# A LoRA-adapted linear layer and an int8 FFN: other opening loads and folds, and the FFN weights' transposes moved behind tile 4's product

### Which function is being tuned?

```python
def cond(x, w, W_base, b_base, As, Bs):        # x 16 x 512 x 512 float32, w 16 x 8
    out = einsum('btc,oc->bto', x, W_base) + b_base
    h = einsum('btc,erc->bter', x, As)         # 8 experts of rank 16
    lora = einsum('bter,eor,be->bto', h, Bs, w)
    return out + lora * (32.0 / 16)

def ffn(lhs, rhs):                             # rhs 512 x 512
    lhs_scale = max(max(abs(lhs), axis=2), 1e-12) / 127
    rhs_scale = max(max(abs(rhs), axis=0), 1e-12) / 127
    q_lhs, q_rhs = int8(clip(round(lhs / lhs_scale))), int8(clip(round(rhs / rhs_scale)))
    return int32(q_lhs @ q_rhs) * lhs_scale * rhs_scale

return x + ffn(cond(x, cond_8, W_base, b_base, As, Bs), ffn_rhs)
```

### What was edited?

- The load of A, B and the coefficients becomes two loads, A with the coefficients ahead of B. Base-weight chunks 0 and 1 come as one load ahead of the first token tiles, chunks 2 and 3 as one behind them.
- VectorE instead of ScalarE makes the high part of B. GpSimd instead of VectorE makes the low part of the first batch's A.
- The first batch's folds go in the order 0, 2, 1, 3. The matmul with the identity is left out; VectorE adds base weights to chunks 0, 2 and 3 behind their folds, and ScalarE copies those of chunk 1 ahead of its fold.
- In batch 1, TensorE does tile 4's product ahead of the 16 FFN transposes. The two take-overs of the FFN weights move into the steps of tile 4 on ScalarE and VectorE, and ScalarE's list for the first batches is put in another order.

The diff without the declarations and the host's layout of the inputs:

```diff
@@ -166,14 +167,12 @@
                 src = x_t_first[lo:hi].rearrange("t p (k c) -> p t k c", k=KC)
                 sp.dma_start(xt[:, 0, lo:hi], src).then_inc(xt_first_in[i], 16)
 
-            def load_weights(i, lo, hi):
-                sp.dma_start(w_base[:, lo:hi], w_base_t[lo:hi].rearrange("k p o -> p k o")).then_inc(w_in[i], 16)
-
-            sp.dma_start(lora_sb[:], lora).then_inc(lora_in, 16)
+            sp.dma_start(a_cond[:], lora_a).then_inc(a_in, 16)
+            sp.dma_start(b_raw[:], lora_b).then_inc(b_in, 16)
+            sp.dma_start(w_base[:, 0:2].rearrange("p k o -> p (k o)"), w_base_01).then_inc(w_in[0], 16)
             for i in range(2):
-                load_weights(i, i, i + 1)
                 load_first_tiles(i, i, i + 1)
-            load_weights(2, 2, KC)
+            sp.dma_start(w_base[:, 2:KC].rearrange("p k o -> p (k o)"), w_base_23).then_inc(w_in[1], 16)
             sp.dma_start(bias_all[:], bias).then_inc(bias_in, 16)
             load_first_tiles(2, 2, NT)
             for h in range(2):
@@ -237,9 +236,9 @@
             def fold(f, s, k):
 
                 if isinstance(f, int) and f < 2 * KC:
-                    pe.wait_ge(first_w_seed_set, f - KC + 1)
+                    pe.wait_ge(first_w_seed_set, f - KC + 2)
                 else:
-                    wait(pe, w_seed_set, f - 2 * KC + 2)
+                    wait(pe, w_seed_set, f - 2 * KC + 1)
                 ps = w_ps[k % 2]
                 nc.tensor.matmul(ps[:], a_chunk(a_hi, s, k), b_hi[:], start=False, stop=False,
                                  skip_group_check=True)
@@ -250,7 +249,7 @@
 
             def first_fold_hi(k):
                 seeded = k == 1
-                nc.tensor.matmul(first_w_ps[k][:], a_chunk(a_hi, 0, k), b_hi[:], start=(k > 1), stop=False,
+                nc.tensor.matmul(first_w_ps[k][:], a_chunk(a_hi, 0, k), b_hi[:], start=not seeded, stop=False,
                                  skip_group_check=seeded)
                 pe.wait_ge(b_lo_set, 1)
                 nc.tensor.matmul(first_w_ps[k][:], a_chunk(a_hi, 0, k), b_lo[:], start=False, stop=False,
@@ -337,19 +336,17 @@
             for ps in (*w_ps, *y_ps, *z_ps, *z_ps):
                 nc.tensor.matmul(ps[:], warm[:], warm[:].unsqueeze(1).to_broadcast([P, O // P, P]),
                                  start=True, stop=True).then_inc(warmed, 1)
-            pe.wait_ge(ident_set, 1)
-            pe.wait_ge(w_in[0], 16)
-            nc.tensor.matmul(first_w_ps[0][:], ident[:], w_base[:, 0], start=True, stop=False)
             pe.wait_ge(a_hi_set, 1)
             pe.wait_ge(b_hi_set, 1)
             first_fold_hi(0)
             first_fold_lo(0)
-            pe.wait_ge(w_seed_set, 1)
+            first_fold_hi(2)
+            first_fold_lo(2)
+            pe.wait_ge(first_w_seed_set, 1)
             first_fold_hi(1)
             first_fold_lo(1)
-            for k in range(2, KC):
-                first_fold_hi(k)
-                first_fold_lo(k)
+            first_fold_hi(3)
+            first_fold_lo(3)
             first_product_chunk(0, 0)
             first_product_chunk(0, 1)
             first_product_chunk(1, 0)
@@ -365,10 +362,10 @@
                     for t in range(NT):
                         j = NT * b + t
                         n = NT * s + t
+                        if first and 2 <= n <= NT:
+                            product(j, b, s, t)
                         if first and n == NT:
                             ffn_weights()
-                        if first and 2 <= n <= NT:
-                            product(j, b, s, t)
                         if first and n == NT - 1:
                             ffn_scales_spread()
                         if folds and t == 0:
@@ -415,8 +412,10 @@
 
             def weights_hi(f, s, k):
 
-                if isinstance(f, int) and 2 <= f < KC:
-                    act.wait_ge(w_eff_set, f - 1)
+                if isinstance(f, int) and f < KC and f != 1:
+                    act.wait_ge(w_eff_set, max(f, 1))
+                elif isinstance(f, int) and f == 1:
+                    act.wait_ge(folded, 3)
                 else:
                     wait(act, folded, f + 1)
                 if k == 0:
@@ -448,8 +447,11 @@
 
             def first_seed_w(f, k):
 
-                act.wait_ge(w_lo_set, f - 3 if f < KC + 2 else f - 1)
-                act.wait_ge(w_in[min(k, 2)], 16)
+                if f < KC:
+                    act.wait_ge(warmed, 2)
+                else:
+                    act.wait_ge(w_lo_set, f - 3 if f < KC + 2 else f - 1)
+                act.wait_ge(w_in[k // 2], 16)
                 nc.scalar.copy(w_ps[k % 2][:], w_base[:, k]).then_inc(first_w_seed_set, 1)
 
             def integers(j, t):
@@ -482,13 +484,12 @@
                 act.wait_ge(f_spread, 1)
                 nc.scalar.copy(f_scale[:], z_ps[0][:]).then_inc(f_scale_set, 1)
 
-            act.wait_ge(lora_in, 16)
-            nc.scalar.copy(b_hi[:], b_raw).then_inc(b_hi_set, 1)
             gated_a_hi(0, 0)
+            first_seed_w(1, 1)
             first_tokens_hi(0)
             weights_hi(0, 0, 0)
+            weights_hi(1, 0, 1)
             first_tokens_hi(1)
-            weights_hi(1, 0, 1)
             gated_a_hi(1, 1)
             for k in range(2, KC):
                 weights_hi(k, 0, k)
@@ -509,19 +510,18 @@
                 first_seed_w(NT + 2, 2)
                 seed_y(3, 3)
                 integers(0, 0)
+                first_seed_w(NT + 3, 3)
+                weights_hi(NT + 2, 1, 2)
                 seed_y(NT, 0)
                 tokens_hi(0, 1, 0)
-                first_seed_w(NT + 3, 3)
+                quantize(1, 1)
                 quantize_ffn_weights(0)
-                weights_hi(NT + 2, 1, 2)
-                quantize_ffn_weights(1)
-                quantize(1, 1)
-                take_ffn_scales()
                 weights_hi(NT + 3, 1, 3)
                 integers(1, 1)
+                take_ffn_scales()
+                quantize_ffn_weights(1)
                 seed_y(NT + 1, 1)
                 tokens_hi(0, 1, 1)
-                take_ffn_weights()
                 quantize(2, 2)
                 tokens_hi(0, 1, 2)
                 integers(2, 2)
@@ -538,6 +538,13 @@
                         j = NT * b + t
                         n = NT * s + t
                         quantize(j - 1, (n - 1) % PT)
+                        if first and n == NT:
+                            integers(j - 1, (t - 1) % NT)
+                            seed_y(j + 3, (t - 1) % NT)
+                            tokens_hi(i + s, 1 - s, t)
+                            take_ffn_weights()
+                            weights_hi(j + NT, 1 - s, t)
+                            continue
                         if not (last and s == 1):
                             weights_hi(j + NT, 1 - s, t)
                         if not (last and n > NT):
@@ -563,14 +570,14 @@
                                         ALU.mult, ALU.mult).then_inc(a_gated_set, 1)
 
             def weights(f, k):
-                dve.wait_ge(folded, f + 1)
-                dve.wait_ge(w_in[2], 16)
+                dve.wait_ge(folded, (1, 3, 2, 4)[f])
+                dve.wait_ge(w_in[k // 2], 16)
                 ps = w_bank(f, k)
                 nc.vector.tensor_tensor(ps[:], ps[:], w_base[:, k], ALU.add).then_inc(w_eff_set, 1)
 
             def seed_w(f, k):
 
-                wait(dve, w_lo_set, 0 if isinstance(f, int) and f < KC else f - 1)
+                wait(dve, w_lo_set, f - 1)
                 nc.vector.tensor_copy(w_ps[k % 2][:], w_base[:, k]).then_inc(w_seed_set, 1)
 
             def weights_lo(f, s, k):
@@ -615,17 +622,19 @@
                 dve.wait_ge(f_step_set, 1)
                 nc.vector.reciprocal(f_inv[:], f_step[:]).then_inc(f_inv_set, 1)
 
+            def take_ffn_weights():
+                dve.wait_ge(f_transposed, 1)
+                nc.vector.tensor_scalar_add(f_q[:, 2:4].rearrange("p k n -> p (k n)"),
+                                            z_ps[1][:].bitcast(i16), -Q_OFF).then_inc(f_q_set, 1)
+
             nc.vector.memset(warm[:], 1.0).then_inc(warm_set, 1)
-            dve.wait_ge(lora_in, 16)
+            dve.wait_ge(a_in, 16)
             gate_a(0, 0)
+            dve.wait_ge(b_in, 16)
+            nc.vector.tensor_copy(b_hi[:], b_raw[:]).then_inc(b_hi_set, 1)
             dve.wait_ge(b_hi_set, 1)
-            nc.vector.tensor_tensor(b_lo[:], b_raw, b_hi[:].bitcast(fp32), ALU.subtract).then_inc(b_lo_set, 1)
-            dve.wait_ge(a_hi_set, 1)
-            nc.vector.tensor_tensor(a_lo[:, 0], a_gated[:, 0], a_hi[:, 0].bitcast(fp32), ALU.subtract
-                                    ).then_inc(a_lo_set, 1)
-            dve.wait_ge(warmed, 2)
-            dve.wait_ge(w_in[1], 16)
-            seed_w(1, 1)
+            nc.vector.tensor_tensor(b_lo[:], b_raw[:], b_hi[:].bitcast(fp32), ALU.subtract).then_inc(b_lo_set, 1)
+            weights(0, 0)
             gate_a(1, 1)
```

(29 more changed lines are left out.)

### Where does the old version spend its time?

One profiled execution on the slowest core, in us unless ns is written; L12 is line 12 of the kernel. 1 busy time (PEld: TensorE's weight loads), 2 busy tenths in 40 slices (PEclk: granted clock), 3 DMA queues, 4 the chain that ended last, 5 costly groups with the idle time before them and its releaser, 6 DMA issues.

```text
span 290.6 us, 4556 instructions
## 1 busy us (share of the span) xinstructions
PE 283.1 (97%) x1258; PEld 206.7 (71%) x1258; DVE 205.8 (71%) x411; ACT 193.1 (66%) x346; POOL 180.6 (62%) x149
## 2 busy tenths in 40 slices
PE   8999999999999999999999999999999999999993
PEld 3786777777777777777777777777777777787761
DVE  3886679767677876867777676877767687665456
ACT  4889986667577576658657666766756766665430
POOL 1572586666857657675765766566585665666353
PEclk9999999999999999999999999999999999999998
DMA  7994255978857494765839567593866749445584
GB/s 237 416 417 88 56 164 131 283 184 262 210 201 251 126 310 159 243 190 201 288 108 297 191 206 217 170 319 113 259 223 189 235 142 320 133 122 192 158 296 156
DMA packets 44938, 61.48 MB, mean 212 GB/s; under 512 B 34944, under 2 KB 35200, under 8 KB 40960
## 3 DMA queue, kind: packets, MB, share of 16 engines
q1 hardware_dynamic: 44928, 61.36, 66.3%
HBM read 36.45 MB, written 16.78 MB: 183 GB/s over the span
## 4 chain that ended last, share of the span: by engine, by line
PE 95%; DMA 2%; DVE 1%; SPq 0%; issue 0%; DVEq 0%
PE y_ps L267 20%; PE y_ps L269 20%; PE y_ps L270 20%; PE z_ps L312 18%; PE w_ps L246 5%; PE w_ps L244 5%; PE w_ps L248 5%; DMA w_base<-w_base_t_dram 2%; PE w_ps L394 1%; DVE z_last L685 1%; DVE out_sb L695 0%; PE z_ps L324 0%; PE z_ps L331 0%; DVE w_ps L574 0%; PE w_ps L253 0%
## 5 line engine op out<-in xcount | busy, mean ns | idle before, releaser
L715 POOL TENSOR_TENSOR xt_lo<-xt,xt_hi 128x512 fp32r<-128x512 f32 x64 | 82.0, 1283 | 94.8 <-ACT xt_hi L434 86.7
L267 PE MATMUL y_ps<-w_hi,xt_hi 128*128 128x512 f32 x256 | 100.4, 392 | 0.0
L269 PE MATMUL y_ps<-w_lo,xt_hi 128*128 128x512 f32 x256 | 99.7, 390 | 0.0
L270 PE MATMUL y_ps<-w_hi,xt_lo 128*128 128x512 f32 x256 | 99.6, 389 | 0.0
L439 ACT ACTIVATE q<-y_ps,y_inv 128x512 f32<-128x512 f32 x64 | 44.0, 688 | 64.8 <-DVE y_inv L594 64.8
L724 POOL TENSOR_TENSOR out_sb<-z,x_res 128x512 f32<-128x512 f32 x62 | 80.0, 1293 | 8.1 <-DVE z L601 8.1
L588 DVE TENSOR_REDUCE y_max<-y_ps 128x1 f32<-128x512 f32 x64 | 44.2, 690 | 53.0 <-PE y_ps L270 53.0
L312 PE MATMUL z_ps<-f_q,q_t 128*128 128x512 bf16 x244 | 58.0, 380 | 0.0
L267 PEld LDWEIGHTS y_ps<-w_hi,xt_hi 128*128 128x128 f32 x256 | 48.1, 188 | 10.6
L269 PEld LDWEIGHTS y_ps<-w_lo,xt_hi 128*128 128x128 f32 x256 | 48.2, 188 | 10.3
L270 PEld LDWEIGHTS y_ps<-w_hi,xt_lo 128*128 128x128 f32 x256 | 48.1, 188 | 10.2
(11 more groups left out here) (70 smaller groups left out, 151.4 us busy)
## 6 DMA issues: line engine op xcount, KB each, us to landing
x_res<-x_in_dram SPq DMA_DIRECT2D x16, 1024.0 KB, 6.1
xt<-x_t_dram SPq DMA_DIRECT2D x15, 1024.0 KB, 5.0
out_dram<-out_sb SPq DMA_DIRECT2D x30, 512.0 KB, 3.2
f_raw<-ffn_w_dram SPq DMA_DIRECT2D x2, 512.0 KB, 8.0
q_t<-q_int SPq DMA_TRANSPOSE x62, 2.6
out_dram<-out_sb SPq DMA_DIRECT2D x3, 256.0 KB, 2.0
lora_sb<-lora_dram SPq DMA_DIRECT2D x1, 520.0 KB, 3.4
w_base<-w_base_t_dram SPq DMA_DIRECT2D x2, 256.0 KB, 4.3
```

What stands on the lines that cost most here:

```text
L267: nc.tensor.matmul(ps[:], hi, w_hi[:, s, k], start=(k == 0 and not seeded), stop=False, skip_group_check=seeded)
L269: nc.tensor.matmul(ps[:], hi, w_lo[:, s, k], start=False, stop=False, skip_group_check=seeded)
L270: return nc.tensor.matmul(ps[:], lo, w_hi[:, s, k], start=False, stop=(k == KC - 1), skip_group_check=seeded)
L715: nc.gpsimd.tensor_tensor(xt_lo[:, s, t], xt[:, s, t], xt_hi[:, s, t].bitcast(fp32), ALU.subtract).then_inc(xt_lo_set, 1)
```

### How long did it take before?

| | before |
|---|---|
| median of 3 runs | 292.5 us (292.42 to 292.52) |
| profiled execution | 292.31 us, of which the span is 290.6 us |
| granted TensorE clock, mean | 0.996 |
| TensorE (PE) busy | 283.1 us, 97% of the span |
| VectorE (DVE) / ScalarE (ACT) / GpSimd (POOL) busy | 71% / 66% / 62% |
| chain that ended last | PE 95%, DMA 2%, DVE 1% |

### What happened to the run time?

New time over old: 1.0263, so slower.

The changed kernel took 300.14 us (median of 6 runs, 299.39 to 300.73), the kernel before 292.46 us beside it (291.97 to 293.44). The ratio is 1.0263, with a 95% interval of 1.0252 to 1.0274: slower by 7.7 us, where 296.1 us and at most 298.4 us were forecast. The profiled execution took 300.45 us, with a span of 298.7 us.

What follows compares the result with a forecast made beforehand. TensorE, busy for 97% of the span, was taken to bound the kernel. The sum was 292.5 - 0.9 (opening) + 4.45 (late take-over), about 296.1 us, between 294.8 and 298.4, with a 0.89 chance of slower.

Steps and rivals of the forecast that it cites:

- ScalarE's late take-over of the FFN weights: Ahead of batch 1's integer product: it starts 9.65 us after the last fold instead of about 5.2, costing 4.45 us.
- the opening: Before the first product: folding chunks 0 and 2 first and dropping the identity product starts it 0.9 us earlier.
- the fall of TensorE's clock: After TensorE's long idle time: first matmuls at half pace could add up to 2 us more, outside the sum.
- The 0.61 us: TensorE's wait ahead of the FFN transposes for ScalarE's copy of the FFN scales: 0.61 us, now covered by tile 4's product.

### Why was the prediction wrong?

The direction was right, the time wasn't: 296.1 us were forecast, at most 298.4, and 300.14 us were measured, against 292.46 us before. The main cost, ScalarE's late take-over of the FFN weights, was forecast at 4.45 us and came to 4.60 us. Two other terms of the sum failed: the opening, put at 0.9 us won, lost 0.98 us in the profile (0.2 to 0.9 us as the only change), and the fall of TensorE's clock, left out, cost 2.2 us.

**The main cause was foreseen and sized rightly.** TensorE can't start the first integer product before ScalarE has taken over its half of the transposed FFN weights, and the change puts that take-over behind tile 3's quantization and batch 2's first token split. The forecast was that the product would start 9.65 us after batch 1's last fold; it started 9.78 us after it (35.49 against 25.71), and 5.18 us after it before the change (29.89 against 24.71). That is 4.60 us, against 4.45 forecast, and TensorE's idle time ahead of it was 5.41 us. With the take-over put back behind tile 5's token split, the kernel took 294.64 us instead of 300.14; with the split of weight chunk 8, which the change had delayed in the same way, put back as well, it took 293.39 us. So these two places in ScalarE's list, with what the idle time does to the clock, cost about 6.6 us of the 7.7 (ratio 1.0036 against 1.0263). TensorE's new order, the transposes behind tile 4's product, was left in there, and so isn't what costs. That the forecast of this step came so close is no luck: in the profile the same instructions stand ahead of the take-over that the prediction had added up.

**The clock was left out of the sum.** The prediction named the fall of TensorE's clock in the idle time as something that could add up to 2 us, and set the likeliest case without it. It fell: TensorE waited from 30.1 to 35.5 us, and the granted clock was 1.00 (2.4 GHz) until 32 us, 0.50 (1.2 GHz) from 33 to 39 us, and 1.00 again from 40 us. The eight matmuls of the integer product took 3.59 us where they had taken 1.74, and the fold behind them 1.06 us (0.43 + 0.39 + 0.24) instead of 0.70: 2.2 us more. With the wait filled by 22 matmuls that add zeros, the take-over still as late, the eight matmuls took 1.90 us and the kernel 297.63 us, 2.3 us less by the ratios (1.0183 against 1.0263). So of the 2.2 us all but the 0.16 us between 1.74 and 1.90 go with the clock. The idle time thus cost twice, once while it lasted and once more at half pace behind it. The Trainium skill says of the engine in "TensorE: Matmul & The Clock Gate", Part 1: "the default state is throttled, and activity releases the throttle." The trace agrees, with 0.50 granted behind the idle time and 1.00 once matmuls had run again.

**The opening was forecast with the wrong sign.** The prediction took 0.9 us off because the identity matmul went away and chunks 0 and 2 could be folded without base weights. In the profile the first fold of batch 1 came 0.98 us later (16.54 against 15.56), and the opening alone, with the FFN part as before, made the kernel 0.2 to 0.9 us slower (292.85 us, ratio 1.0020), with that fold 0.54 us later. The error was to count the waits that the change takes from the folds, and not to follow the chain up to the first product. TensorE's folds do start earlier (5.01 against 5.77 us), but the product also needs the tokens' low half, and that now waits in series: load of the base weights to 7.91 us, ScalarE's seed of chunk 1 (0.59), its split of tile 0 (0.62), GpSimd's low half (1.30), product at 10.67 us. Before, ScalarE split tile 0 at 6.27 us, ahead of all that:

```profile
6.27 0.62 ACT L429 CAST xt_hi<-xt 128x512 fp32r<-128x512 f32 x1 [0.94 <-DMA xt<-x_t_first_dram]
```

Two loads in place of the one large load moved the landing by only 0.16 us and didn't help (293.02 us). With ScalarE's token splits first again the chain left GpSimd and the first fold of batch 1 moved from 15.95 to 15.66 us, but the time, 292.92 us, can't be told from 293.02. That profile is 0.10 us behind the kernel before at this fold (15.56) and at VectorE's last instruction; another 0.3 us of its span lies behind that instruction, in the last stores. So the traces explain the late fold by ScalarE's order and by when the base weights land, which varies: in the five profiles with the change's opening, ScalarE's copy of chunk 1, which waits for that load, starts between 6.61 and 8.29 us. Where the 0.1 to 0.8 us come from by which the kernel with the token splits first is still slower (ratio 1.0004 to 1.0028) stays open.

**The 0.61 us were won, and were small.** Ahead of the transposes TensorE no longer waits. These 0.61 us had been an effect of the same list, as the prediction had it: the transposes wait for ScalarE's copy of the FFN scales, which ended at 25.21 us, and they started at 25.31.

So the sum was -0.9 + 4.45 = 3.55 us, and by the profile it is 0.98 + 0.02 + 4.60 + 2.21 = 7.81 us. With the clock's 2.2 us alone the forecast would have been 298.3 us, and with the opening's 0.98 us alone 298.0; it took both to come to 300.

### What carries over to other kernels?

When a wait on one engine is covered by moving other work in front of it, look at who consumes the result next: here the take-over that hands it on was put 16 instructions behind batch 1's last fold in ScalarE's list, and 0.61 us of waiting became 5.41. The place of one instruction in an in-order list can be costed by adding up the list's rows (9.65 us forecast, 9.78 measured). The 5.41 us wait on TensorE had a second price behind it, 2.2 us at half the clock, and such a price belongs in the sum.

### What was not expected of the hardware?

VectorE's gating of batch 1's A took 0.48 us in the kernel with the new opening and the FFN part as before, and 1.56 us in the changed kernel with only ScalarE's take-over put back early. The timelines of VectorE and GpSimd of the latter show what differed:

```profile
7.93 1.56 DVE L569 TENSOR_SCALAR a_gated<-a_cond 128x512 f32<-128x512 f32 x1
```

```profile
7.92 1.29 POOL L726 TENSOR_TENSOR xt_lo<-xt,xt_hi 128x512 fp32r<-128x512 f32 x1 [1.19 <-ACT xt_hi L428]
```

They started together, and VectorE's instruction ended 0.28 us after GpSimd's (9.49 against 9.21); in the other kernel it ran from 8.16 to 8.64, ahead of GpSimd's at 8.85. The Trainium skill, "SBUF — State Buffer", section "Who interferes with whom", says that the two share a pair of ports, that a `tensor_scalar` on VectorE can take it, and that the second comer waits for the whole instruction. The row fits that in part: VectorE ended only behind GpSimd, but 0.28 us is less than the 0.48 us that its instruction takes alone. It came to 1.08 us more in this profile, 0.73 us more in the one with the token splits first (1.21 us), and to nothing in the five others with the new opening, where GpSimd's instruction started later than VectorE's. TensorE waited 0.8 us on VectorE's low part of the weights in the profile with 1.56 us.

The opening can lose the clock too. In the profile of the changed kernel with the wait filled by 22 matmuls, TensorE waited 1.12 us, until 8.93 us, for ScalarE's copy of chunk 1. The windows read (window, its length, PE busy us (instructions), granted clock, DMA share, GB/s):

```profile
8.00:10.00 2.00, 1.07 (x3) 0.74 1.01 388
10.00:12.00 2.00, 2.00 (x6) 0.50 1.05 414
```

That run took 299.52 us with a mean granted clock of 0.991, the other four 297.44 to 298.06 us with 0.997 to 0.999. So the longest run of this kernel is the one that lost the clock in its opening; it is one run, and no other profile shows it.
